# Front stage of a two-layer transformer kernel: value weights on ScalarE's queue, bias as a late single row, engines reordered

**Profile.** The page is one execution under the profiler, slowest core; times in us unless marked ns, Lnnn a source line. Parts: engine busy times, 40 slices in busy tenths (PEclk is TensorE's granted clock), DMA queues, the critical chain, the costliest instruction groups (busy, mean ns, idle before and its releaser), DMA issues. The chain is left out here.

```text
span 1286.7 us, 20473 instructions
## 1 busy us (share of the span) xinstructions
PE 1194.9 (93%) x6274; PEld 958.7 (75%) x6274; DVE 961.2 (75%) x2164; ACT 861.1 (67%) x1748; POOL 943.4 (73%) x953
## 2 busy tenths in 40 slices
PE   2999999769999999999999999999999999857976
PEld 2788788647877878788787888778787787645876
DVE  4987222268888888888888888888988888478524
ACT  1888423148878888788787887778877888625411
POOL 1664323279999999999899999989989899416543
PEclk9999999879999999999999999999999999978788
DMA  6364300101101011010110101101011010030001
GB/s 173 132 185 171 119 1 1 29 1 50 34 17 36 15 51 33 18 49 3 50 33 17 50 2 49 34 18 50 10 41 34 19 36 18 1 102 1 1 17 49
DMA packets 62666, 56.32 MB, mean 44 GB/s; under 512 B 7392, under 2 KB 50784, under 8 KB 62560
## 3 DMA queue, kind: packets, MB, share of 16 engines
q1 hardware_dynamic: 61840, 52.75, 13.8%
q10 hardware_dynamic: 720, 2.27, 0.5%
HBM read 36.13 MB, written 18.87 MB: 43 GB/s over the span
## 5 line engine op out<-in xcount | busy, mean ns | idle before, releaser
L922 POOL TENSOR_TENSOR a_g<-a_g,a_e 128x128 f32<-128x128 f32 (+7 forms) x256 | 361.8, 1423 | 23.4 <-ACT a_e L813 23.4
L1146 PE MATMUL a_bank<-a_wt,a_v 128*128 128x512 f32 (+3 forms) x768 | 265.3, 489 | 2.1 <-ACT a_wt L851 1.2
L813 ACT ACTIVATE a_e<-a_e,a_nmax 128x128 f32<-128x128 f32 (+7 forms) x256 | 190.1, 767 | 73.8 <-DVE a_nmax L992 73.7
L1146 PEld LDWEIGHTS a_bank<-a_wt,a_v 128*128 128x128 f32 x768 | 141.9, 191 | 103.9 <-issue 81.2
L982 DVE CUSTOM_DVE_ANT_0 a_e<-a_scores,a_g 128x128 f32<-128x128 f32 (+7 forms) x256 | 190.4, 753 | 18.7 <-issue 9.6
L804 ACT ACTIVATE a_g<-a_scores 128x128 f32<-128x128 f32 (+7 forms) x256 | 163.6, 647 | 48.2 <-PE a_bank L1128 22.5
L1011 DVE SCALAR_TENSOR_TENSOR a_rot_b<-a_bank,a_bias,a_sin 64x512 f32<-64x512 f32 x256 | 192.0, 750 | 3.7
L822 ACT ACTIVATE a_e<-a_g 128x128 f32<-128x128 f32 (+7 forms) x256 | 173.5, 679 | 11.3 <-POOL a_g L922 9.5
L1128 PE MATMUL a_bank<-ident,a_g 128*128 128x128 f32 x1152 | 169.4, 274 | 4.8 <-DVE a_rot_b L1011 2.4
L937 POOL TENSOR_TENSOR a_rot_a<-a_rot_a,a_rot_b 128x512 f32<-128x512 f32 x128 | 164.9, 1288 | 11.7 <-DVE a_rot_b L1011 11.7
L947 POOL TENSOR_TENSOR a_qk_lo<-a_rot_a,a_qk_hi 128x512 fp32r<-128x512 f32 x128 | 163.6, 1289 | 0.0
(11 more groups left out here) (208 smaller groups left out, 2631.8 us busy)
## 6 DMA issues: line engine op xcount, KB each, us to landing
v_scr<-f_v_out SPq DMA_DIRECT2D x64, 256.0 KB, 2.4
a_v<-v_scr SPq DMA_DIRECT2D x32, 512.0 KB, 4.2
a_raw<-in_w_qkv SPq DMA_DIRECT2D x16, 385.5 KB, 3.3
acc<-in_x SPq DMA_DIRECT2D x4, 512.0 KB, 8.5
f_raw_v<-in_w_qkv SPq DMA_DIRECT2D x16, 128.0 KB, 3.5
a_raw_o<-in_w_o SPq DMA_DIRECT2D x16, 128.0 KB, 2.0
out<-acc SPq DMA_DIRECT2D x8, 256.0 KB, 2.1
f_idx<-in_idx ACTq DMA_DIRECT2D x2, 688.0 KB, 9.5
```

What stands on the lines that cost most here:

```text
L813: act.activation(r, r, ACT.Exp, bias=nmax[:, w.batch, t:t + 1], scale=1.0).then_inc(exp_done, 1)
L922: pool.tensor_tensor(a, a, e[:, t % 4, 0:(t + 1) * P], ALU.mult).then_inc(mult_done, 1)
L1146: last = pe.matmul(bank[:, a:CH], v[:, w.batch, k, :], wt[c][:, k, a:CH], start=(k == 0), stop=(k == 4 * c + 3))
```

**Old kernel.**

- median of 3 runs: 1291.13 us (1290.48 to 1291.16)
- the profiled execution's own time: 1288.46 us
- its span in the profile: 1286.7 us
- busy in the span: TensorE, VectorE, GpSimd, ScalarE: 93%, 75%, 73%, 67%
- mean granted clock of TensorE: 0.965 of full speed

**Reference program.**

```python
def reference(...):
    xn = _layernorm(x, axis=-1)          # x: 2 x 1024 x 256, float32
    x = x + _L0_attn_ref(xn, ...) + _L0_ffn_ref(xn, ...)
    xn = _layernorm(x, axis=-1)
    return x + _L1_attn_ref(xn, ...) + _L1_ffn_ref(xn, ...)

# in _L0_attn_ref, 16 heads of 128
    v = jnp.einsum('bpd,hde->bphe', resid_pre, W_V) + b_V

# in _L0_ffn_ref
    w = lut[idx]                         # gate and up 688 x 256, down 256 x 688
    h = jax.nn.silu(gate) * up
```

**Patch.** The four loads of the value weights for the first round go to ScalarE's queue, ahead of the identity and the table; the four groups of x are then issued at once on SyncE's queue, followed by the three pieces of the table's indices, which ScalarE's queue had before. The value bias is loaded as one row instead of the same row twice; GpSimd issues this load, for the first round after the value weights and the second group of x have arrived. The lower part of the bias is written to partition 32 from row 0. On TensorE the product with the bias moves from the first to the last place of a value step, and with it the wait for the bias; the transposes of a group stand behind the second value step of the group before. ScalarE, VectorE and GpSimd get new orders: ScalarE copies six values before the weight pieces begin, and takes weights and bias of the later rounds at set counts of values.

```diff
--- before.py
+++ after.py
@@ -199,18 +199,11 @@
                     sp.dma_start(raw_v[:, :, i * DH:(i + 1) * DH],
                                  w_qkv[4 * q + i, :, MV:MV + KT * DH].rearrange("p (k n) -> p k n", k=KT)
                                  ).then_inc(rawv_in, 16)
-                wait(sp, vb_done, q)
-                sp.wait_ge(zeroed, 1)
-                for row in (0, 32):
-                    sp.dma_start(vb_raw[row:row + 1, :], w_qkv[4 * q:4 * q + 4, :, MV + KT * DH + 2]
-                                 .rearrange("h n -> (h n)").unsqueeze(0),
-                                 allow_slow_non_contiguous=True).then_inc(vbraw_in, 16)
-
-            sp.dma_start(acc[:, 0:TG, :], x_v[0]).then_inc(x_in[0], 16)
-            sp.dma_start(acc[:, TG:2 * TG, :], x_v[1]).then_inc(x_in[1], 16)
-            load_values(0)
-            for g in range(2, G):
+
+            for g in range(G):
                 sp.dma_start(acc[:, g * TG:(g + 1) * TG, :], x_v[g]).then_inc(x_in[g], 16)
+            for i, (a, b) in enumerate(((0, WG), (WG, 2 * WG), (2 * WG, WCOLS))):
+                sp.dma_start(idx_sb[:, a:b], idx[:, a:b]).then_inc(idx_in[i], 16)
             sp.wait_ge(ones_done, 2)
             sp.dma_start(bo[:, :], b_o[0, :].partition_broadcast(P)).then_inc(bo_in, 16)
 
@@ -229,10 +222,12 @@
 
         @block.scalar
         def _(act):
+            for i in range(4):
+                act.dma_start(raw_v[:, :, i * DH:(i + 1) * DH],
+                              w_qkv[i, :, MV:MV + KT * DH].rearrange("p (k n) -> p k n", k=KT)
+                              ).then_inc(rawv_in, 16)
+            act.dma_start(ident[:, :], ident_d).then_inc(ident_in, 16)
             act.dma_start(lut_sb[:, :], lut[0, :].partition_broadcast(P)).then_inc(lut_in, 16)
-            act.dma_start(ident[:, :], ident_d).then_inc(ident_in, 16)
-            for i, (a, b) in enumerate(((0, WG), (WG, 2 * WG), (2 * WG, WCOLS))):
-                act.dma_start(idx_sb[:, a:b], idx[:, a:b]).then_inc(idx_in[i], 16)
 
             def roots(g):
                 act.wait_ge(var_done, g + 1)
@@ -252,7 +247,9 @@
                 if q >= 2:
                     act.wait_ge(val_done, T * (q - 1))
                 act.activation(wv_hi[:, q % 2, :, :], raw_v[:, :, :], ACT.Copy).then_inc(wvhi_done, 1)
-                act.wait_ge(vbraw_in, 32 * (q + 1))
+
+            def value_bias(q):
+                act.wait_ge(vbraw_in, 16 * (q + 1))
                 act.activation(vb[:, q % 2, :], vb_raw[:, :], ACT.Copy).then_inc(vbhi_done, 1)
 
             def values(n):
@@ -293,21 +290,32 @@
                     act.wait_ge(down_step, c * IT)
                 act.activation(ht_hi[0:m, i, :], h32[0:m, i % 2, :], ACT.Copy).then_inc(hhi_done, 1)
 
-            for g in range(3):
-                roots(g)
+            roots(0)
             value_weights(0)
+            roots(1)
             upper(0)
+            value_bias(0)
+            roots(2)
+            upper(1)
+            values(0)
+            values(1)
             roots(3)
-            for g in range(1, G):
-                upper(g)
-            done = 0
+            upper(2)
+            for n in range(2, 6):
+                values(n)
+            upper(3)
+            done = 6
             act.wait_ge(dlut_done, 1)
             for m, (off, cols) in enumerate(PIECES):
                 for j in range(ACT_CANDS):
                     candidate_of(m, j)
                     if j:
-                        if done % T == 4 and done // T + 1 < NG:
-                            value_weights(done // T + 1)
+                        if done in (8, 22, 38):
+                            value_weights((8, 22, 38).index(done) + 1)
+                        if done in (11, 25, 41):
+                            value_bias((11, 25, 41).index(done) + 1)
+                        if done == NV:
+                            continue
                         values(done)
                         done += 1
                 if m:
@@ -336,6 +344,17 @@
                     pool.tensor_scalar(candidate(m, j, cols), bit[:, m % 2, 0, 0:cols], dlut[:, j:j + 1],
                                        lut_sb[:, 2 * j:2 * j + 1], ALU.mult, ALU.add).then_inc(pcand_done, 1)
 
+            def load_bias(q):
+
+                if q == 0:
+                    pool.wait_ge(zeroed, 1)
+                    pool.wait_ge(rawv_in, 64)
+                    pool.wait_ge(x_in[1], 16)
+                wait(pool, vb_done, q)
+                pool.dma_start(vb_raw[0:1, :], w_qkv[4 * q:4 * q + 4, :, MV + KT * DH + 2]
+                               .rearrange("h n -> (h n)").unsqueeze(0),
+                               allow_slow_non_contiguous=True).then_inc(vbraw_in, 16)
+
             def value_weights(q):
                 pool.wait_ge(wvhi_done, q + 1)
                 pool.tensor_tensor(wv_lo[:, q % 2, :, :], raw_v[:, :, :], wv_hi[:, q % 2, :, :].bitcast(F32),
@@ -352,6 +371,7 @@
             pool.memset(bo[:, 0:P], 0.0).then_inc(ones_done, 1)
             pool.wait_ge(ones_done, 1)
             pool.tensor_scalar(ones_v[:, :], bo[:, 0:P], 0.0, 1.0, ALU.mult, ALU.add).then_inc(ones_done, 1)
+            load_bias(0)
             value_weights(0)
             pool.wait_ge(dlut_done, 1)
             pool.wait_ge(bo_in, 16)
@@ -363,6 +383,8 @@
                     t = acc[:, m * TG:(m + 1) * TG, :]
                     pool.tensor_tensor(t, t, bo[:, :].unsqueeze(1).to_broadcast([P, TG, D]),
                                        ALU.add).then_inc(bo_done, 1)
+                if m in (0, 3, 6):
+                    load_bias(m // 3 + 1)
                 if m in (1, 4, 7):
                     value_weights(m // 3 + 1)
                 if m:
@@ -415,7 +437,7 @@
             def value_bias(q):
 
                 dve.wait_ge(vbhi_done, q + 1)
-                dve.tensor_tensor(vb[32:33, q % 2, :], vb_raw[32:33, :], vb[32:33, q % 2, :].bitcast(F32),
+                dve.tensor_tensor(vb[32:33, q % 2, :], vb_raw[0:1, :], vb[0:1, q % 2, :].bitcast(F32),
                                   ALU.subtract).then_inc(vb_done, 1)
 
             def bits(m):
@@ -450,14 +472,15 @@
                 dve.tensor_tensor(t, t, down[:, :, 0:D], ALU.add).then_inc(acc_done, 1)
 
             statistics(0)
-            for g in range(G):
-                if g == 2:
-                    value_bias(0)
+            normalise(0)
+            statistics(1)
+            lower(0)
+            value_bias(0)
+            normalise(1)
+            for g in range(2, G):
+                statistics(g)
+                lower(g - 1)
                 normalise(g)
-                if g + 1 < G:
-                    statistics(g + 1)
-                if g:
-                    lower(g - 1)
             dve.wait_ge(lut_in, 16)
             dve.tensor_tensor(dlut[:, :], lut_sb[:, :].rearrange("p (j two) -> p j two", two=2)[:, :, 1],
                               lut_sb[:, :].rearrange("p (j two) -> p j two", two=2)[:, :, 0],
@@ -467,8 +490,8 @@
             for m, (off, cols) in enumerate(PIECES):
                 if m + 1 < len(PIECES):
                     bits(m + 1)
-                if m in (2, 5, 8):
-                    value_bias(m // 3 + 1)
+                if m in (2, 4, 7):
+                    value_bias((2, 4, 7).index(m) + 1)
 
                 n = 7 * m
                 for b, step in ((1, 1), (2, 2), (3, 4)):
@@ -507,29 +530,27 @@
                 q, t = n // T, n % T
                 if t == 0:
                     pe.wait_ge(wvlo_done, q + 1)
-                    pe.wait_ge(vb_done, q + 1)
                 if n >= 4:
                     pe.wait_ge(vout_done, n - 3)
                 r = slice(t * P, (t + 1) * P)
                 o = down[:, n % 4, :]
-                pe.matmul(o, ones_v[:, :], vb[:, q % 2, :], start=True, stop=False)
                 for kt in range(KT):
-                    pe.matmul(o, xt_hi[:, kt, r], wv_hi[:, q % 2, kt, :], start=False, stop=False)
+                    pe.matmul(o, xt_hi[:, kt, r], wv_hi[:, q % 2, kt, :], start=(kt == 0), stop=False)
                     pe.matmul(o, xt_hi[:, kt, r], wv_lo[:, q % 2, kt, :], start=False, stop=False)
-                    last = pe.matmul(o, xt_lo[:, kt, r], wv_hi[:, q % 2, kt, :], start=False, stop=(kt == KT - 1))
-                last.then_inc(val_done, 1)
+                    pe.matmul(o, xt_lo[:, kt, r], wv_hi[:, q % 2, kt, :], start=False, stop=False)
+                if t == 0:
+                    pe.wait_ge(vb_done, q + 1)
+                pe.matmul(o, ones_v[:, :], vb[:, q % 2, :], start=False, stop=True).then_inc(val_done, 1)
 
             pe.wait_ge(ident_in, 16)
             transposes(0)
-            transposes(1)
             pe.wait_ge(ones_done, 2)
             for g in range(G):
-                if g == 1:
-                    transposes(2)
-                    transposes(3)
                 pe.wait_ge(xt_lo_done, KT * (g + 1))
                 for t in range(g * TG, (g + 1) * TG):
```

(2 more changed lines are left out.)

**Effect.** About level: a run takes 0.28% more time than it did.

The change made the kernel a little slower: 1291.2 us (median of 20 runs, 1288.9 to 1295.1) against 1286.78 us for the kernel before, timed beside it (20 runs, 1284.68 to 1291.22). The ratio is 1.0028, with a 95% interval of 1.0017 to 1.0039. The times of the kernel before lie in two groups, 13 of the 20 at 1284.7 to 1287.7 us and 7 at 1290.3 to 1291.2, so that the 1291.13 us of its three first runs is the upper group alone and the ratio is that of the means (1291.3 to 1287.7 us), not of the medians. The profiled execution took 1289.97 us, its span 1288.2 us.

A forecast was written before the change was run, and what follows sets the result against it. TensorE was taken to bound the kernel: first value at about 16 us, plus 103 us of products and 11 us of extras, ends the values near 130 us instead of 139.4, 9 us less; forecast 1282 us, range 1275 to 1289.

The forecast's parts named there:

- the 9 us: Whole gain forecast: the values end at about 130 us instead of 139.4, and nothing later takes it back.
- TensorE bounds the front, so only its beginning can win: Value products: TensorE is busy 20.00 of 20.00 us once they flow, so time can be won only before that.
- First value at about 16 us: Start of TensorE's first value: about 16 us instead of 27.54, with x issued first and the bias closing a product.
- All 64 values in 103 us of products, plus 11 us for clock, transposes and stalls: Value stretch on TensorE: 64 x 1.61 = 103 us, plus 11 us for slow clock start, four transpose rounds and new stalls.
- my term for a slow start: Value stretch on TensorE: the slow start of the clock, a share of the 11 us with no size of its own.
- Nothing later takes the lead back, as the weight selection begins earlier too: After the values: the 9 us stay won to the kernel's end, since weight selection also begins earlier.
- The way to a slower kernel that I named: First value bias lands as late as before, VectorE is held; selection and values start 4 us later: 1295 us; slower 0.08.

**Why the prediction was wrong.**

I forecast 1282 us, 9 us faster, counted from 1291.13 us; measured were 1291.2 us against 1286.8 for the kernel before, a ratio of 1.0028 (1.0017 to 1.0039). Not the base but the 9 us failed. The main cause is one wait. TensorE needs the bias of the second round of values split into an upper and a lower part. VectorE writes the lower one only after its work on weight piece 1 and the bits of piece 3, at 61.74 us. TensorE stands 7.28 us before the bias product of value 16, and runs the next value in 3.15 us instead of 1.63, as its granted clock has fallen to 0.50. With this one split moved one weight piece to the front the changed kernel took 1283.0 us, a ratio of 0.9958 (0.9944 to 0.9971) to the kernel before: the whole loss and more hangs on that place in VectorE's list.

- **"TensorE bounds the front, so only its beginning can win": right, but incomplete.** TensorE was busy 20.00 of 20 us in the kernel before, and that hid how close the next engine followed. There the split of the second bias ended at 61.15 us and TensorE took it at 61.25. A full TensorE in the busy table doesn't say how much earlier it could run before it meets a wait.
- **"First value at about 16 us": right, but the close hit is luck.** It started at 16.17 us instead of 27.54, after a VectorE instruction of 0.17 us had taken 2.71 beside a GpSimd instruction. In two further traces, of kernels whose lists are the same up to there, it started at 14.66 and 14.82 us and gained nothing by that: its bias product stood at 19.71 us in the first trace and at 20.11 and 20.32 in these.
- **"All 64 values in 103 us of products, plus 11 us for clock, transposes and stalls": the 11 us were mis-sized.** From 16.17 us to the last value's copy at 140.92 us are 124.75 us, so 21.8 us beside the products: 7.92 for biases (7.28 second round, 0.64 first), 3.57 for copies of earlier values (1.23 and 2.34), 3.99 for transposes, and a rest of about 6.3 us, which is mostly products at half pace (0.43 us from one to the next and not 0.23). They run so at 63 to 65 us, where the granted clock reads 0.50, and at 16 to 24 us, where it reads 1.00 all the same: that part of my term for a slow start is there, but the granted clock doesn't show it.
- **"Nothing later takes the lead back, as the weight selection begins earlier too": this is the step that failed.** I took it that VectorE's work on the feed-forward weights moves with the front, and gave no row for it. The selection began at 43.87 us, before at 43.27. VectorE reaches it only after the last group of x is split, that waits for transposes which the change puts behind value 9 on TensorE, and the split ended at about 43.0 us (with these transposes two values earlier the selection began at 40.88 us). Copied out, value 15 was 7.2 us ahead of the kernel before (54.57 against 61.73 us) while VectorE was ahead by nothing; at value 16 the lead was gone (63.30 against 63.14). The change also lets ScalarE copy six values before the weight pieces begin, so that value 16 falls into piece 2 and no longer into piece 3 (values and pieces counted from 0; this is read from the lists, no run put the six copies back). It moves the splits of the third and fourth round from pieces 5 and 8 to 4 and 7, but leaves that of the second in piece 2.
- **The way to a slower kernel that I named, a bias that lands late and holds up VectorE: the right kind, the wrong round.** I feared the first round's bias. It did hold back the second normalisation (ScalarE waited 3.08 us for its load), but cost TensorE only 0.64 us, and 2.54 and 2.60 us in the two further traces, one of them of a kernel that took 1283.0 us. The second round's, which I did not follow through the lists, cost 7.28.
- **The end of the weight pieces adds about 1.9 us.** The hidden layer's first activation waits on ScalarE for the stores of the values and for the last weight piece. Before, the stores came last, 3.7 us after the last copy (140.02 to 143.74 us); now they would have allowed about 145.2 us by the same 3.7 us (an estimate), but the weights came later and the activation's table load only at 147.09. With the split moved, the values ended 6.8 us before those of the kernel before, but the heads block, which follows the front, began only 3.4 us before. In that trace 1.8 us of the difference are the late weights, and 1.55 us lie behind the table load, where the granted clock read 0.50 from 144 to 146 us after a wait of 3.28 us; the changed kernel kept 1.00 after a wait of 3.30 us. I tried no run on either.

Two further runs agree with this, but don't decide it. With the last transposes two values earlier the changed kernel took 1289.0 us (ratio 1.0005, 0.9992 to 1.0019): VectorE's split ended 3.3 us earlier and TensorE came 2.9 us earlier, and the wait stayed at 6.89 us. With all of x loaded first in the kernel before and nothing else changed, it took 1286.01 us, a ratio of 0.9989 (0.9972 to 1.0006): the first value came only 1.87 us earlier, as the value weights were now late, and the heads block 1.82 us earlier.

**What to carry to other kernels.**

When an engine that is always busy is to start earlier, list for each later thing it takes from another engine when that was ready and when it was taken; the smallest difference, here 0.1 us, is all the lead that survives unless that producer moves as well. In lists worked through in order, a count such as "split the next bias at piece 2" belongs to a count on another engine ("value 16 falls into piece 3"); who shifts one must shift the other. And a wait on TensorE can cost more than its length: 7.28 us brought another 1.5 us at the lower clock in the next value.

**What the runs showed of the hardware.**

Short VectorE instructions grew when they met a GpSimd instruction: the split of the second bias took 2.70 us instead of 0.68 while a GpSimd addition of 128x1024 ran for 2.41 us (in the kernel with the last transposes two values earlier), and ended 0.54 us behind it; in the changed kernel the four bit operations of piece 3 took 3.41 us instead of 1.08 with the same addition running beside them (58.60 to 61.01 us). The Trainium skill, SBUF — State Buffer, section "Who interferes with whom", says that a VectorE instruction with two inputs in SBUF contends with a GpSimd instruction that reads SBUF, and that contention is over a shared pair of ports, held as an exclusive lock. The split has two such inputs, started 0.25 us behind the addition, and its 2.70 us agree.

The bias row, 2 KB in all, asked for by GpSimd at 10.77 us, was there for ScalarE only at 18.31 us. The issue of a load can itself be slow: four loads of value weights took SyncE 8.89 us to issue behind the four groups of x (the kernel before with x loaded first), and four of the same size 1.92 us at 14.01 us in the changed kernel.

TensorE's lower level shows in the distance from one 128x512 product to the next: 0.43 us after a wait of 7.28 us, with a granted clock of 0.50, and 0.23 us once it is back at 1.00, the two levels of 1.2 and 2.4 GHz. After short waits it fell in one execution and not in another: after 2.34 us for the same copy it stayed at 1.00 in the changed kernel, and read 0.50 from 44 to 47 us with the split moved.
